# A graph network's final stage: half of the blocks transposed by VectorE in 32x32 squares, loaded by quarters of 32 features

## What was changed

In the final stage the blocks with an odd number, without the last eight, are handled in another way (45 blocks). The sums of such a block are loaded by four transfers, one for each quarter of 32 features; quarter a goes to partitions 32a to 32a+31, in pieces of 32 numbers (128 bytes), placed so that one VectorE instruction, which transposes the 16 squares of 32x32 in each 32 partitions by themselves, gives the whole block with features on partitions, in SBUF (`xn`, free in this stage). TensorE transposes nothing for these blocks. The first silu reads the squares from SBUF, the product with w2 starts a fresh PSUM bank, and VectorE adds that bank, b2 and the squares before the third silu. All y loads are issued one block earlier than before. The final stage's semaphores for x loads and stores are those of the first stage, counted on.

```diff
@@ first_stage and final_stored: the final stage takes over semaphores of the first
+            ring_x_in = [(x_in[s], 16 * len(range(s, NB, NX))) for s in range(4 + ND, 8 + ND)]
+            ring_stored = [(h_stored[s], 16 * len(range(s, NB, 4))) for s in range(4)]
...
@@ final_stage
+            x_in, x_before = zip(*ring_x_in)
+            stored, stored_before = zip(*ring_stored)
...
+            sT_done, h_done = fsem("squares_T"), fsem("h_done")
+            SQUARE = (1, 3)
+            PARTS = P // Q
+            def in_squares(k, lag=0):
+                return k.slot(lag) in SQUARE and not (k.peeled and k.c - lag >= NA)
...
+            def square_of(s):
+                return xn[:, s, :, :].rearrange("p t f -> p (t f)")
...
@@ sync: load_y
                         if k.has(lag + 4):
-                            sp.wait_ge(yT_done, k.n(lag + 3))
+                            if in_squares(k, lag + 4):
+                                sp.wait_ge(sT_done, squares(k, lag + 4))
+                            else:
+                                sp.wait_ge(yT_done, others(k, lag + 4))
                             alone(sp, passed)
-                        sp.dma_start(yin[:, s, :, :], xb_view(rows_of(k)(lag), ysum)).then_inc(y_in[s], 16)
+                        rows = ysum[rows_of(k)(lag), :]
+                        if in_squares(k, lag):
+                            for a in range(PARTS):
+                                sp.dma_start(yin[a * Q:(a + 1) * Q, s, :, :].rearrange("r j (c f) -> r j c f", f=Q),
+                                             rows[:, a * Q:(a + 1) * Q].rearrange("(c r j) f -> r j c f", r=Q, j=TB)).then_inc(y_in[s], 16)
+                        else:
+                            sp.dma_start(yin[:, s, :, :], xb_view(rows_of(k)(lag), ysum)).then_inc(y_in[s], 16)
...
                         load_y(k, -1)
-                    load_y(k, -2)
+                        load_y(k, -2)
+                    load_y(k, -3)
...
@@ vector
+                def squares_T(k, lag):
+                    if k.live(lag) and in_squares(k, lag):
+                        s = k.slot(lag)
+                        dve.wait_ge(y_in[s], y_loads(k, lag))
+                        if k.has(lag + 4) and in_squares(k, lag + 4):
+                            dve.wait_ge(s3_done, k.n(lag + 3))
+                        nc.vector.transpose(square_of(s), yin[:, s, :, :].rearrange("p t f -> p (t f)")).then_inc(sT_done, 1)
+                def residual(k, lag):
+                    if k.live(lag) and in_squares(k, lag):
+                        s = k.slot(lag)
+                        dve.wait_ge(b_done, k.n(lag - 1))
+                        dve.wait_ge(s1_done, k.n(lag - 1))
+                        nc.vector.scalar_tensor_tensor(out=square_of(s), in0=BANK_X[s][:, :], scalar=b2_sb[:, m:m + 1], in1=square_of(s),
+                                                       op0=ALU.add, op1=ALU.add).then_inc(h_done, 1)
                 def body(k):
+                    if k.peeled and k.c == 0:
+                        squares_T(k, 0)
+                    residual(k, 2)
                     if k.live(3):
...
+                    squares_T(k, -1)
...
@@ scalar: silu1 and silu3
-                        nc.scalar.activation(s1[:, s, :], BANK_X[s][:, :], ACT.Silu).then_inc(s1_done, 1)
+                        nc.scalar.activation(s1[:, s, :], square_of(s) if in_squares(k) else BANK_X[s][:, :], ACT.Silu).then_inc(s1_done, 1)
...
-                        nc.scalar.activation(s3[:, s, :], BANK_X[s][:, :], ACT.Silu, bias=b2_sb[:, m:m + 1]).then_inc(s3_done, 1)
+                        if in_squares(k, 2):
+                            act.wait_ge(h_done, squares(k, 2))
+                            nc.scalar.activation(s3[:, s, :], square_of(s), ACT.Silu).then_inc(s3_done, 1)
+                        else:
+                            act.wait_ge(b_done, k.n(1))
+                            nc.scalar.activation(s3[:, s, :], BANK_X[s][:, :], ACT.Silu, bias=b2_sb[:, m:m + 1]).then_inc(s3_done, 1)
...
@@ tensor
-                    if k.live():
+                    if k.live() and not in_squares(k):
...
-                        nc.tensor.matmul(BANK_X[s][:, :], w2_sb[:, m, :], s2[:, s, :], start=False, stop=True,
+                        if in_squares(k, 2) and k.has(6):
+                            pe.wait_ge(s3_done, k.n(5))
+                        nc.tensor.matmul(BANK_X[s][:, :], w2_sb[:, m, :], s2[:, s, :], start=in_squares(k, 2), stop=True,
                                          skip_group_check=True).then_inc(b_done, 1)
```

More of the change, by code:

```diff
@@ L873, in drained @@
                 eng.wait_ge(row_done, NA)
-            return stored, made, drained, h_made, late_x_in, (sync, gpsimd, vector, scalar, tensor)
+            return stored, made, drained, h_made, late_x_in, ring_x_in, ring_stored, (sync, gpsimd, vector, scalar, tensor)
         def rows_of(k):
@@ L888, in wait_stored, with final_stored, final_stage @@
                 eng.wait_ge(stored[b % 4], 16 * (b // 4 + 1))
-        def final_stored(eng, stored):
+        def final_stored(eng, stored, before):
             for b in range(NB - 4, NB):
-                eng.wait_ge(stored[b % 4], 16 * (b // 4 + 1))
-        def final_stage(edges_added, late_done, late_s3_of):
+                eng.wait_ge(stored[b % 4], before[b % 4] + 16 * (b // 4 + 1))
+        def final_stage(edges_added, late_done, late_s3_of, ring_x_in, ring_stored):
             m = NMLP - 1
@@ L904, in fsem @@
                 return sem("f_" + nm)
-            x_in = [fsem(f"x_in{i}") for i in range(4)]
+            x_in, x_before = zip(*ring_x_in)
+            stored, stored_before = zip(*ring_stored)
             y_in = [fsem(f"y_in{i}") for i in range(4)]
-            stored = [fsem(f"stored{i}") for i in range(4)]
             yT_done, s1_done, a_done, s2_done, b_done, s3_done, o_done, row_done = (fsem(s) for s in (
@@ L910, in final_stage, with squares, others, y_loads @@
             passed = fsem("waits_passed")
+            sT_done, h_done = fsem("squares_T"), fsem("h_done")
[3 more added lines that the diff above has]
+                return k.slot(lag) in SQUARE and not (k.peeled and k.c - lag >= NA)
+            def squares(k, lag=0):
+                upto = k.c - lag
+                if k.peeled:
+                    return sum(c % 4 in SQUARE for c in range(min(upto + 1, NA)))
+                return (k.i + upto // 4) * len(SQUARE) + sum(s <= upto % 4 for s in SQUARE)
+            def others(k, lag=0):
+                upto = k.c - lag
+                if k.peeled:
+                    return upto + 1 - squares(k, lag)
+                return (k.i + upto // 4) * (4 - len(SQUARE)) + sum(s not in SQUARE for s in range(upto % 4 + 1))
+            def y_loads(k, lag=0):
+                if not k.peeled:
+                    return k.uses(lag) * (16 * PARTS if k.slot(lag) in SQUARE else 16)
+                own = range(k.slot(lag), k.c - lag + 1, 4)
+                return sum(16 * PARTS if c % 4 in SQUARE and c < NA else 16 for c in own)
+            def square_of(s):
+                return xn[:, s, :, :].rearrange("p t f -> p (t f)")
             def steps(eng, body):
@@ L941, in sync @@
                 steps(sp, body)
-                final_stored(sp, stored)
+                final_stored(sp, stored, stored_before)
             def vector(dve):
+                def squares_T(k, lag):
[12 more added lines that the diff above has]
+                                                       op0=ALU.add, op1=ALU.add).then_inc(h_done, 1)
                 def body(k):
+                    if k.peeled and k.c == 0:
+                        squares_T(k, 0)
+                    residual(k, 2)
                     if k.live(3):
@@ L948, in body @@
                         dve.wait_ge(o_done, k.n(2))
-                        dve.wait_ge(x_in[q], k.uses(3) * 16)
+                        dve.wait_ge(x_in[q], k.uses(3) * 16 + x_before[q])
                         if k.has(7):
-                            dve.wait_ge(stored[q], k.uses(7) * 16)
+                            dve.wait_ge(stored[q], k.uses(7) * 16 + stored_before[q])
                         nc.vector.tensor_tensor(rowout[:, q, :, :].rearrange("p t f -> p (t f)"), BANK_O[:, :],
                                                 xin[:, q, :, :].rearrange("p t f -> p (t f)"), ALU.add).then_inc(row_done, 1)
+                    squares_T(k, -1)
                 steps(dve, body)
@@ L961, in silu1 @@
                         s = k.slot()
-                        act.wait_ge(yT_done, k.n(-1))
+                        if in_squares(k):
+                            act.wait_ge(sT_done, squares(k))
+                        else:
+                            act.wait_ge(yT_done, others(k))
                         if k.has(4):
                             act.wait_ge(a_done, k.n(3))
-                        nc.scalar.activation(s1[:, s, :], BANK_X[s][:, :], ACT.Silu).then_inc(s1_done, 1)
```

(19 more changed lines are left out.)

## The computation

```python
def _resmlp(x, w1, b1, w2, b2, wout):
    h = x + silu(silu(x) @ w1 + b1) @ w2 + b2
    return silu(h) @ wout

h = maximum(layernorm(x), 0)
# first stage: xx = _resmlp(h, weights 0), for all nodes
# edges: three more _resmlp on gathered rows of h, gated by the edge's attributes,
#        summed by source node and added to xx, which gives y
x = x + _resmlp(y, weights 4)      # final stage, for all nodes
```

## Baseline

| | |
|---|---|
| median of 3 runs | 1169.51 us (1167.19 to 1170.66) |
| span of the profiled execution | 1167.6 us |
| TensorE busy | 1106.1 us (95%) |
| ScalarE busy | 757.1 us (65%) |
| VectorE busy | 635.5 us (54%) |
| GpSimd busy | 463.0 us (40%) |
| data moved by DMA | 191.51 MB, mean 164 GB/s |
| final stage | about from 855 us to the end |

### Profiler output for the unedited kernel

The page is one execution under the profiler, slowest core; times in us unless marked ns, Lnnn a source line. Parts: engine busy times, 40 slices in busy tenths (PEclk is TensorE's granted clock), DMA queues, the critical chain, the costliest instruction groups (busy, mean ns, idle before and its releaser), DMA issues.

```text
span 1167.6 us, 22917 instructions
## 1 busy us (share of the span) xinstructions
PE 1106.1 (95%) x6787; PEld 751.3 (64%) x6787; DVE 635.5 (54%) x2304; ACT 757.1 (65%) x1423; POOL 463.0 (40%) x426
## 2 busy tenths in 40 slices
PE   3799999899995899999999999999889999999998
PEld 2466766677773466676666666767556666666665
DVE  9999885878762456556565565565512222222222
ACT  2488999789995565655655656555356666666654
POOL 3077773077775346556555565563500000000000
PEclk9999999999998899999999999999999999999999
DMA  8389779477755033333333333334357878888774
GB/s 261 106 264 346 255 254 314 167 232 252 259 180 141 25 66 60 64 59 47 55 49 54 59 50 54 58 44 87 60 176 253 263 254 263 260 249 264 266 241 149
DMA packets 163582, 191.51 MB, mean 164 GB/s; under 512 B 58050, under 2 KB 82538, under 8 KB 163359
## 3 DMA queue, kind: packets, MB, share of 16 engines
q1 hardware_dynamic: 125166, 145.35, 40.6%
q0 software_dynamic: 24208, 19.29, 10.1%
q10 hardware_dynamic: 14112, 25.70, 5.8%
HBM read 94.06 MB, written 96.20 MB: 163 GB/s over the span
## 4 chain that ended last, share of the span: by engine, by line
PE 86%; DVE 9%; DMA 2%; issue 2%; ACT 1%; POOL 0%; SPq 0%; POOLq 0%; ACTq 0%; DVEq 0%
PE bank L1035 8%; PE quad L1023 7%; PE bank L1593 6%; PE bank L858 6%; PE quad L841 6%; PE quad L1027 5%; PE bank L1603 5%; PE bank L1667 4%; PE quad L848 4%; PE bank L1635 4%; PE bank L1668 4%; PE quad L1012 3%; DVE stat L521 2%; PE quad L826 2%; DVE onehot L633 2%; PE quad L1677 2%
## 5 line engine op out<-in xcount | busy, mean ns | idle before, releaser
L1247 POOL DMA_INDIRECT node_sums<-rowout,row_i x98 | 154.9, 1581 | 188.1 <-ACT rowout L1509 165.6
L952 DVE TENSOR_TENSOR rowout<-bank,xin 128x512 f32<-128x512 f32 x98 | 67.8, 692 | 248.7 <-PE bank L1035 248.7
L1035 PEld LDWEIGHTS bank<-wo_sb,s 128*128 128x128 f32 x784 | 102.8, 192 | 47.7 <-issue 47.7
L1280 DVE SCALAR_TENSOR_TENSOR h<-bank,b_sb,hT 128x512 f32<-128x512 f32 (+1 forms) x75 | 55.5, 740 | 138.9 <-PE bank L1603 138.9
L465 POOL DMA_INDIRECT edges_by_src<-pay,rank_i x98 | 99.8, 1019 | 70.9 <-DVE rank_i L662 42.0
L465 POOL DMA_INDIRECT edges_by_low<-pay,rank_i x98 | 98.3, 1003 | 62.1 <-DVE rank_i L662 32.2
L858 PEld LDWEIGHTS bank<-wo_sb,s 128*128 128x128 f32 x720 | 94.7, 192 | 42.9 <-issue 42.9
L751 ACT ACTIVATE xn<-xin,nbias,rnorm 128x128 f32<-128x128 f32 x216 | 103.6, 491 | 14.8 <-DVE nbias L572 14.7
L72 POOL DMA_INDIRECT yin<-node_h,er x98 | 94.7, 967 | 38.1 <-issue 29.2
L1035 PE MATMUL bank<-wo_sb,s 128*128 128x128 f32 x784 | 103.5, 275 | 0.9 <-DVE rowout L952 0.9
L1023 PE MATMUL quad<-s,w_sb 128*128 128x512 f32 x196 | 101.7, 601 | 0.1
(11 more groups left out here) (208 smaller groups left out, 2313.2 us busy)
## 6 DMA issues: line engine op xcount, KB each, us to landing
xin<-in_x_dram SPq DMA_DIRECT2D x196, 256.0 KB, 3.2
node_h<-xn SPq DMA_DIRECT2D x98, 256.0 KB, 2.8
yin<-node_sums SPq DMA_DIRECT2D x98, 256.0 KB, 3.6
out_dram<-rowout ACTq DMA_DIRECT2D x98, 256.0 KB, 3.5
node_sums<-rowout SPq DMA_DIRECT2D x90, 256.0 KB
border_sums_by_tile<-border_sums SPq DMA_DIRECT2D x24, 256.0 KB, 2.0
node_sums<-zeros SPq DMA_DIRECT2D x8, 256.0 KB
edges_by_low<-pay,rank_i POOLq DMA_INDIRECT x98
```

The lines of the kernel that those rows point to most:

```text
L1035: last = nc.tensor.matmul(BANK_O[:, j * P:(j + 1) * P], s3[:, s, j * P:(j + 1) * P], wo_sb[:, m, :], start=True, stop=True)
L1247: nc.gpsimd.indirect_dma_start(out=ysum, out_offset=bass.IndirectOffsetOnAxis(ap=row_i[:, t % 2, j:j + 1], axis=0), in_=urow[:, t % 2, j, ...
```

## Measured

Run time went down by 1.3%.

| | before | after |
|---|---|---|
| median | 1169.1 us (1167.19 to 1170.66, 4 runs) | 1153.9 us (1150.02 to 1155.02, 4 runs) |
| ratio to before | | 0.9867, 95% interval 0.9847 to 0.9886 |
| span of the profiled execution | 1167.6 us | 1148.1 us |
| last edge sums landed | 851.85 us | 847.03 us |
| first addition of x in the final stage | 864.35 us | 859.51 us |

The account below looks back on a forecast made before the run. The prediction took TensorE to set the final stage's pace: 1169.5 us, less 19.8 us of transposes, plus 1.8 us for starting and uneven arrival, gives 1151.5 us, range 1146 to 1180.

Parts of the forecast that it names:

- the full term: Final stage, TensorE: 0.44 us of transposes taken from each of 45 odd blocks, 19.8 us, all on the path.
- What it adds lies on engines with room: Final stage: two more VectorE operations per second block, 2.8 us of a pair's 5.66 us; ScalarE's three activations stay.
- the added latency fits: Final stage: the residual's added latency fits, since each later product is a full step behind; no size given.
- A term with the wrong cause: Final stage: perhaps 1 to 2 us lost to starting and uneven arrival, entered as 1.8 us.
- The doubt about the transfers: Final-stage loads: 12.9 ns a 128-byte piece, 1.65 us a square block, 5.7 us a pair against TensorE's 5.66.
- a fuller queue: Final-stage transfers: each one's 0.81 us contains waiting that more queued transfers should squeeze, so TensorE still sets the pace.
- The strongest case to the other side: Final-stage loads: strided 128-byte piece costs 18 ns or more, 6.35 us a pair against 6.10, 1181 us; slower overall 0.28.

## Looking back

### Why the prediction was right, and where its sum was off

**Right: what bounds the stage, and what the change removes.** The prediction said that TensorE alone sets the pace of the final stage, 3.05 us a block, and that 45 blocks without transposes give 45 x 0.44 = 19.8 us. The main cause of the measured 15.2 us is this: 1169.1 us before, 1153.9 after, and in the trace 0.44 us of transposes are gone from every second step. A pair of blocks took 6.09 us before and 5.76 after, where 5.66 were left to TensorE. With one line moved, so that VectorE transposes ahead of its addition of x, the kernel took 1150.0 us against 1169.4 before on the same chip, 19.4 us less, at 5.654 us a pair. From 3.047 to 2.827 us a block over 90 blocks is 19.8 us: the full term, measured.

**Mis-sized: "What it adds lies on engines with room".** The prediction summed VectorE's busy time (2.8 of 5.66 us a pair; measured 24.57 of 50 us, so that part was good) and said that the added latency fits because each product is a full step behind. It looked at the addition that replaces the accumulation in PSUM (the residual) only. The latency that didn't fit is that of the transpose: it stood last in VectorE's order, behind an addition that waits for TensorE, so it ended late although VectorE had idled for 2.4 us just before. ScalarE, which takes its work in order too, waited up to 1.8 us for it and did its second silu late, and TensorE's product with w1 waited 0.21 us in every second pair. Over the stage that is 5.76 us a pair in place of 5.66, about 4 us. Four runs show it: transposing earlier on VectorE and, separately, letting ScalarE do its second silu first both brought 2.827 us a block from 2.880; and doing the transpose twice cost 24 us in the late place (1178.0 us) and nothing that can be told from noise in the early one (1152.0 us against 1150.0).

**A term with the wrong cause.** The prediction set 1.8 us against the gain for the start of the stage and uneven arrival of loads. With plain loads for all blocks the kernel took the same 1153.9 us, so the arrival of loads cost nothing, and the stage's first addition of x came 12.5 us after the last edge sums, before and after. So that term measured nothing for the cause it was given. It stood in by luck for the wait above, at less than half of its size, which is most of the 2.4 us between the forecast of 1151.5 us and the result.

**The doubt about the transfers was sized well, and didn't bite.** The prediction worked out 12.9 ns for a 128-byte piece and 1.65 us for a block of them, 5.7 us a pair, as much as TensorE needs. With nothing changed but the loads, the busy share of the transfers rose from 0.81 to 0.94 at the same pace, which makes 1.6 us a block. The Trainium skill, DMA: Bandwidth & Descriptors, section Specifications, says that a transfer below 512 B does not reach line rate. The trace agrees, taken for the single pieces, since 256 KB in 128-byte pieces kept the engines about twice as long as in 2 KB pieces (1.6 against 0.81 us). The prediction still let TensorE set the pace, because a fuller queue should squeeze waiting out of that sum. The outcome is right and the reason is not shown: with the early transpose the share was 0.99 of 5.65 us, 5.6 us a pair, hardly less than the sum, and yet no load was waited for and 278 GB/s were moved, against 258 before. The strongest case to the other side, 18 ns a piece and 1181 us, did not come.

**What the prediction didn't see.** The first limit that this way of loading meets is SyncE, not the transfers. With all 90 blocks ahead of the last eight handled in the new way the kernel took 1251.2 us, 4.00 us a block, because SyncE issues five transfers a block and one of the small-piece kind starts every 0.77 us (0.58 us of issue and a gap). With one of a block's four quarters moved to ScalarE's queue it took 1186.7 us, and with plain loads 1157.4. At half of the blocks SyncE has, by an estimate from the spacing of its issues in that run (0.71 us for a plain one, 3.24 for four small-piece ones), 3 x 0.71 + 3.24 = 5.4 us of issuing in a pair of 5.66: the change stops just short of it.

Two things stay open. The wait of 0.21 us comes at blocks 1, 5, 9 and so on, and not at 3, 7, 11: with only the first kind handled in the new way, the same 0.2 us was lost at each. The addition ahead of their transpose starts about 0.2 us later against TensorE's last product, and the kernel before has the same rhythm of four blocks, its additions 3.21, 3.07, 2.86 and 3.05 us apart; what makes this rhythm isn't known. And it is open what bounds the case of all blocks at 3.24 us a block once SyncE is relieved.

### What to carry to other kernels

Work moved to an idle engine must be placed in that engine's order, not only fit in its busy time: put what others wait for ahead of an operation that itself waits, and look at the engines between the two that take their work in order. To find out whether the place of an added operation costs time, double it in the one place and then in the other; the place with slack shows itself at once. When a load is cut into small pieces, count the issues of the queue as well as the time of the transfer engines. And when two versions lie within 2 us, compare the pace in the middle of a stage, since its start can differ by as much.

### What the runs showed of the hardware

- One issue on SyncE took 0.33 us for a plain transfer of 256 KB (128 pieces of 2 KB), and 0.58 us, every 0.77 us, for 64 KB in 512 pieces of 128 bytes.
- The busy share of the transfers, as the profile counts it, is no ceiling. From 900 to 1100 us it was 0.99 at 278 GB/s with no load waited for (early transpose), 0.82 at 196 GB/s where SyncE set the pace (all blocks in small pieces), and 1.10 at 242 GB/s with small pieces from two queues at once:

```profile
900.00:1100.00 200.00, 174.77 (x739) 106.08 (x738) 130.86 (x186) 107.73 (x186) 0.00 (x0) 1.00 1.10 242
```

- VectorE's transpose of 128x512 float32 in 32x32 squares took 0.70 us, about as much as its addition of the same size (0.69 us). The Trainium skill, VectorE: DVE Perf Modes, section The three transpose paths, gives 311 ns for 128x128 in bf16 and says that the squares are transposed each by itself, four by four in a 128x128 tile. Four times its figure would be 1.24 us, an estimate from that page; the 0.70 us measured here for four times the elements, in float32, is less. That the squares stay apart is what the loads by quarters are made for; no trace shows it.
- With all blocks in small pieces TensorE was busy for 153.28 of 200 us, and its clock fell again and again to the lower level, 1.2 GHz (0.50 from 1013.2 to 1016.4 us, for one, after TensorE had waited for ScalarE), 0.93 in the mean. With one quarter moved to ScalarE's queue it was busy for 174.77 us and the clock stayed at 1.00, the level of 2.4 GHz, as in all other kernels from 900 to 1100 us.
- At the start of the stage TensorE waits for the first loads, 2.2 us before. There the clock fell in most of the profiled executions, and one wide product took 1.82 us in place of 0.86. It did not fall in those with the early transpose and with 23 blocks in the new way, though TensorE waited there too. What decides isn't shown.

```profile
857.00:859.00 2.00, 1.98 (x7) 1.05 (x6) 0.00 (x0) 0.86 (x2) 0.00 (x0) 0.50 1.00 326
856.12 1.82 PE quad L1023 x2
```
